# Cross-attention and MoE block on one core: the order of all loads remade, weights from a second queue, output weights folded in the first batch

## Chip, core and metric

One NeuronCore of one Trainium2 chip runs the whole kernel in one launch. The metric is the device time of an execution in microseconds; lower is better.

## What is computed

For each of 16 batches, 56 rows of x (width 128) attend, with 16 heads, to 1500 rows of a context; then a small self-attention and a mixture of 8 experts follow. All is float32. The part that the change touches:

```python
q = einsum('...i,hio->...ho', layernorm(x), Wq)          # 16 heads of 64
k = einsum('...i,hio->...ho', ctx, Wk)
v = einsum('...i,hio->...ho', ctx, Wv)
logits = einsum('...ihj,...khj->...hik', q, k) * scale + where(mask, 0, -inf)
out = einsum('...hij,...jhk->...ihk', softmax(logits), v)
x = x + out.reshape(..., H * DV) @ Wo
x = x + ffn(layernorm(x))      # rmsnorm, 16-head self-attention, top-2 of 8 experts
```

## The kernel before

**Folded weights.** Per head, Wq and Wk are multiplied once into a 128x128 matrix (`a_w`), and Wv and Wo into another (`b_w`), by `fold_weights` on TensorE (PE): four groups of four heads each, `which` 0 for query and key, 1 for value and output. ScalarE (ACT) copies each group out of PSUM (`take_weights`). So scores are taken directly between folded queries and the raw context, and the weighted context is projected by `b_w`.

**Tiles.** A batch has 16 heads x 56 rows = 896 score rows: 7 tiles of 128 rows. A tile is scored in 3 chunks of 500 columns (21 chunks a batch), each with three matmuls, since every float32 operand is split in a high and a low fp32r part (`kT_hi`, `kT_lo`, `q_hi`, `q_lo`, `v_hi`, `v_lo`, `p_hi`, `p_lo`). ACT makes the high part; the low part is a subtraction, on GpSimd (POOL) for keys and values (L1251, L1245), on VectorE (DVE) for queries and weights of the softmax.

**A tile's way.** The mask (uint8, 187.5 KB) is loaded into one of three buffers; POOL turns it into a bias (`mask_bias`, L1259, two buffers); PE scores (`score`, L372 to L374, two PSUM banks); DVE adds the bias and takes a minimum (`mask_scores`, L942); ACT takes exponentials (L693); DVE inverts the sum (L955); POOL normalises (L1266). `step(b)` then runs 24 units: unit u transposes 125 columns of the tiles of batch b (`turn`, L385), scores chunk u of batch b + 1, and weighs the values of unit u - 2 (`weigh`, L400 to L402). Even steps also project the pair of batches before (`project`) and fold the queries of the next pair (`fold_queries`) in units 21 to 23. Batch 0's scores run ahead of step 0, with no transposing or weighing beside them.

**Orders.** Each engine's program is written out by hand, and engines meet in semaphores. All loads are issued by SyncE (SP) in one order and wait there for their buffer. `load_keys(b)` waits for the low part of keys b - 1, `load_values(b)` for the low part of values b - 1 (one raw buffer each), `load_mask(n)` for the bias of mask n - 3. The order at the start is x, wq, wk, identity, keys 0, masks 0 to 2, wv, wo, values 0, masks 3 to 6, keys 1, twelve small weights of the later stages; then for each b keys b + 2, values b + 1 and the seven masks of batch b + 1. The weights lie in 64 partitions each (heads' width), values in 125, x in 56, everything else large in 128.

Of the kernel before, what the change touches and what calls it, by code (L numbers as in the profile page):

```python
# [5 lines left out]
ALU = mybir.AluOpType  # L6
# [35 lines left out]
ROW2 = 64  # L42
# [20 lines left out]
FOLD_ORDER = (3, 0, 1, 2)  # L63
FOLD_AT = (21, 21, 22, 23)
PROJECT_AT = (4, 5, 6, 7)
HEADS_OUT = H // len(PROJECT_AT)
# [5 lines left out]
def xattn_ffn_kernel(nc: bass.Bass, t, out):  # L72

    ctx, cross, attention, folding = ExitStack(), ExitStack(), ExitStack(), ExitStack()
    with ctx:
# [15 lines left out]
        def sem(name):  # L91
            return ctx.enter_context(nc.semaphore(name))
# [34 lines left out]
        p_hi = [sb(f"p_hi{i}", [KT, 512], F32R) for i in range(NP)]  # L127
        p_lo = [sb(f"p_lo{i}", [KT, 512], F32R) for i in range(NP)]
        o_pair = sb("o_pair", [D, H, 128])

        w_left = early("w_left", [2 * DH, H, D])
        w_right = early("w_right", [2 * DH, H, D])
        wq, wv, wk, wo = w_left[0:DH], w_left[DH:2 * DH], w_right[0:DH], w_right[DH:2 * DH]
        xn = early("xn", [128, PAIRS, D])
# [69 lines left out]
        s_o_set = sem("s_o_set")  # L204
        s_fold = sem("s_fold")
        s_folded = sem("s_folded")
        s_xn = sem("s_xn")
# [63 lines left out]
        @block.sync  # L271
        def _(sp):
            sp.wait_ge(s_set, 1)
            for half in range(2):
                sp.dma_start(x_rows[ROW2 * half:ROW2 * half + SQ, :, :],
                             t["x"].rearrange("(t two) q d -> two q t d", two=2)[half]).then_inc(s_x, 16)
            for w, name in ((wq, "wqT"), (wk, "wkT")):
                sp.dma_start(w, t[name]).then_inc(s_wqk, 16)
            sp.dma_start(ident[:], t["ident"]).then_inc(s_const, 16)

            def load_keys(b):
                if b:
# [12 lines left out]

            load_keys(0)
            for n in range(RAW_MASKS):
                load_mask(n)
            for w, name in ((wv, "wvT"), (wo, "wo")):
                sp.dma_start(w, t[name]).then_inc(s_wvo, 16)  # L300
            load_values(0)
            for n in range(RAW_MASKS, TILES):
                load_mask(n)
            load_keys(1)
            for n, w in attn_w.items():
                sp.dma_start(w[:], t[f"attn_{n}"]).then_inc(s_small, 16)
            for c, name in ((router, "router"), (ln_w, "ln_w"), (cos_t, "cos"), (sin_t, "sin"),
                            (head_sel, "head_sel"), (v_sel, "v_sel")):
                sp.dma_start(c[:], t[name]).then_inc(s_small, 16)
            for b in range(B - 1):  # L310
                if b + 2 < B:
                    load_keys(b + 2)
                load_values(b + 1)
                for n in range(TILES * (b + 1), TILES * (b + 2)):
                    load_mask(n)

            sp.wait_ge(s_o, 2 * B - 2)
            for c, name in ((causal_f, "causal"), (rank_tri, "rank_tri"), (expert_sel_f, "expert_sel")):
# [15 lines left out]
        def _(pe):  # L334
            banks = scores + outT

            def fold_weights(which, g):

                w1, w2, loaded = ((wq, wk, s_wqk), (wv, wo, s_wvo))[which]
                pe.wait_ge(loaded, 32)  # L340
                if which:
                    pe.wait_ge(s_folded, len(banks) + g - 1 if g >= 2 else g + 3)
                o = banks[2 + g % 2] if which else banks[g]
                for k in range(HEADS_FOLD):
                    mm = nc.tensor.matmul(o[:, k * D:(k + 1) * D], w1[:, HEADS_FOLD * g + k, :],
                                          w2[:, HEADS_FOLD * g + k, :], start=True, stop=True)
                mm.then_inc(s_fold, 1)
# [67 lines left out]
            def step(b):  # L415

                last = b == B - 1
                for u in range(UNITS):
# [3 lines left out]
                    if UNITS * b + u >= LAG:  # L422
                        weigh(UNITS * b + u - LAG)
                    if b % 2 == 0 and b and u in PROJECT_AT:
                        project(b // 2 - 1, PROJECT_AT.index(u))
# [26 lines left out]

            for g in range(len(banks)):
                fold_weights(0, g)
# [12 lines left out]
            for d in range(CHUNKS):  # L467
                score(0, d)
                if d in (8, 11, 14, 17):
                    fold_weights(1, (8, 11, 14, 17).index(d))  # L470
            for b in range(B):
# [183 lines left out]
        def _(act):  # L655
            banks = scores + outT

            def take_weights(which, g):

                act.wait_ge(s_fold, len(banks) * which + g + 1)  # L660
                rows = slice(HEADS_FOLD * g, HEADS_FOLD * (g + 1))
                if which:
                    nc.scalar.copy(b_w[:, rows, :], banks[2 + g % 2][:]).then_inc(s_folded, 1)
                else:
                    nc.scalar.activation(a_w[:, rows, :], banks[g][:], ACT.Copy, scale=-SCALE).then_inc(s_folded, 1)
# [53 lines left out]
            def step(b):  # L719
                last = b == B - 1  # L720
                for u in range(UNITS):
                    high_part(UNITS * b + u)
                    if u == LAG and b:
                        take_output(b - 1, 1)
                    if u == NT + LAG:
                        take_output(b, 0)
# [12 lines left out]

            for g in range(len(banks)):  # L740
                take_weights(0, g)
# [4 lines left out]
            for i in range(TILES):  # L746
                if 3 <= i:
                    take_weights(1, i - 3)
                exponentials(0, i)
                if i == 0:  # L750
                    for c in range(2):
                        split_values(0, c)
                if i == 4:
                    for c in range(2):
                        split_keys(1, c)
# [119 lines left out]
        def _(dve):  # L875
# [41 lines left out]
            for half in range(2):  # L917
                dve.wait_ge(s_xT, half + 1)
                nc.vector.tensor_copy(xnT[:, 4 * half:4 * half + 4, :], pT[half][:]).then_inc(s_xT_used, 1)

            def split_queries(pair, k):

# [7 lines left out]
            def mask_scores(b, d):  # L930
# [4 lines left out]
                if c == 0:  # L935
                    dve.wait_ge(s_bias, n + 1)
                    if n in (7, 8, 9, 10):
                        dve.wait_ge(s_folded, 2 * len(scores + outT))
                    if n >= SLOTS:
# [299 lines left out]
        def _(pool):  # L1239
            nc.gpsimd.memset(o_pair[:], 0.0).then_inc(s_o_set, 1)  # L1240

            def split_values(b, c):
# [25 lines left out]
            def step(b):  # L1268
                for u in range(UNITS):
# [128 lines left out]
```

## Time and profile before

| | us |
|---|---|
| median of 3 runs | 981.68 (976.41 to 984.66) |
| the profiled execution | 974.78 |
| its span, by the profile | 973.0 |

The page of the profile describes one execution: busy times by engine, the chain of work that ended last, and the costliest groups of instructions. Further views of its trace are the timeline, the chain in order of time, the waits of an engine by releaser, and tables of busy time, granted clock and DMA traffic by stretch. L942 is line 942 of the kernel. Times are from the start of the span.

### The profile page before, as it was taken

The numbers are of one execution on the slowest core, as the hardware profiler recorded it, in microseconds if no ns is written. First come the engines' busy times: TensorE is split into PE (matmuls) and PEld (weight loads), VectorE is DVE, ScalarE is ACT, GpSimd is POOL, SyncE is SP. The second block draws the span as 40 slices with busy tenths as digits, with TensorE's granted clock in tenths as the row PEclk, the third lists the DMA queues.
The fourth block names the chain that finished last, engine by engine and source line by source line (L and its number), as shares of the span: only waits on it lengthen the run. The fifth ranks groups of instructions, "written<-read, shape, count | busy, mean of one in ns | idle before, by whom it ended". The sixth has DMA issues, their size and how long they took to land.

```text
span 973.0 us, 14594 instructions
## 1 busy us (share of the span) xinstructions
PE 894.8 (92%) x5008; PEld 767.1 (79%) x5008; DVE 666.4 (68%) x1773; ACT 558.8 (57%) x1022; POOL 563.1 (58%) x372
## 2 busy tenths in 40 slices
PE   4849999999999999999999998999998689799997
PEld 4638988898898889889888987988885446678886
DVE  3617775777577567757766774776678658689886
ACT  2525675667567566757656674666463125366664
POOL 2746674746658574755766484666450516177664
PEclk9968999999999999999999999999999979799999
DMA  7322212122122212212221222211111000110100
GB/s 190 91 87 59 70 56 81 45 82 83 37 89 63 80 41 81 73 55 87 57 72 56 80 59 69 64 56 56 32 30 48 1 0 14 44 48 11 57 1 20
DMA packets 26053, 56.61 MB, mean 58 GB/s; under 512 B 3420, under 2 KB 20556, under 8 KB 25724
## 3 DMA queue, kind: packets, MB, share of 16 engines
q1 hardware_dynamic: 25980, 55.68, 19.2%
q8 instruction: 40, 0.66, 0.3%
q14 instruction: 33, 0.27, 0.1%
HBM read 55.22 MB, written 0.46 MB: 57 GB/s over the span
## 4 chain that ended last, share of the span: by engine, by line
PE 84%; DVE 7%; issue 4%; POOL 2%; DMA 1%; ACT 1%; SPq 0%; POOLq 0%; DVEq 0%; ACTq 0%
PE pT L385 15%; PE scores L372 8%; PE outT L400 8%; PE scores L373 8%; PE outT L402 8%; PE scores L374 8%; PE outT L401 8%; PE misc L357 3%; PE misc L410 3%; PE scores L607 2%; PE misc L525 1%; PE pT L618 1%; PE pT L619 1%; PE pT L620 1%; PE scores L608 1%
## 5 line engine op out<-in xcount | busy, mean ns | idle before, releaser
L960 DVE TENSOR_TENSOR p_lo<-pT,p_hi 125x512 fp32r<-125x512 f32 (+1 forms) x384 | 239.0, 623 | 168.8 <-ACT p_hi L702 165.8
L702 ACT CAST p_hi<-pT 125x512 fp32r<-125x512 f32 (+1 forms) x384 | 203.6, 533 | 262.1 <-PE pT L385 262.0
L1259 POOL TENSOR_SCALAR bias_rows<-raw_mask 128x1500 bf16<-128x1500 uint8 x112 | 161.4, 1442 | 241.7 <-DMA raw_mask<-in_mask 127.3
L942 DVE CUSTOM_DVE_ANT_0 p_rows<-scores,bias_rows 128x500 f32<-128x500 f32 x336 | 224.9, 670 | 49.3 <-issue 22.2
L385 PEld LDWEIGHTS pT<-ident,p_rows 128*125 128x125 f32 x1344 | 201.3, 189 | 30.6 <-DVE p_lo L960 11.1
L385 PE MATMUL pT<-ident,p_rows 128*125 128x128 f32 x1344 | 215.4, 277 | 5.7 <-DVE p_lo L960 5.7
L372 PE MATMUL scores<-kT_hi,q_hi 128*128 128x500 f32 x336 | 161.4, 480 | 33.0 <-DVE min_part L942 27.0
L693 ACT ACTIVATE p_rows<-p_rows,min_all 128x1500 f32<-128x1500 f32 x112 | 173.9, 1553 | 12.5 <-DVE min_all L950 12.2
L1266 POOL TENSOR_SCALAR p_rows<-p_rows,inv 128x1500 f32<-128x1500 f32 x112 | 170.4, 1524 | 16.4 <-DVE inv L955 9.1
L400 PE MATMUL outT<-p_hi,v_hi 125*128 125x512 f32 (+1 forms) x384 | 148.2, 386 | 0.1
L402 PE MATMUL outT<-p_hi,v_lo 125*128 125x512 f32 (+1 forms) x384 | 141.7, 369 | 0.0
L401 PE MATMUL outT<-p_lo,v_hi 125*128 125x512 f32 (+1 forms) x384 | 141.4, 368 | 0.0
L373 PE MATMUL scores<-kT_hi,q_lo 128*128 128x500 f32 x336 | 132.7, 395 | 0.0
L374 PE MATMUL scores<-kT_lo,q_hi 128*128 128x500 f32 x336 | 132.6, 395 | 0.0
L1328 POOL TENSOR_TENSOR act_lo<-act_f,act_hi 128x448 fp32r<-128x448 f32 x56 | 77.5, 1398 | 45.6 <-ACT act_hi L835 44.3
L372 PEld LDWEIGHTS scores<-kT_hi,q_hi 128*128 128x128 f32 x336 | 64.7, 192 | 39.3 <-DVE min_part L942 32.2
L401 PEld LDWEIGHTS outT<-p_lo,v_hi 125*128 125x128 f32 x384 | 73.9, 192 | 12.2
L400 PEld LDWEIGHTS outT<-p_hi,v_hi 125*128 125x128 f32 x384 | 72.9, 190 | 12.7 <-DVE p_lo L960 0.4
L402 PEld LDWEIGHTS outT<-p_hi,v_lo 125*128 125x128 f32 x384 | 72.8, 190 | 8.6
L374 PEld LDWEIGHTS scores<-kT_lo,q_hi 128*128 128x128 f32 x336 | 64.5, 192 | 13.3
L1251 POOL TENSOR_TENSOR kT_lo<-raw_kT,kT_hi 128x750 fp32r<-128x750 f32 x32 | 57.7, 1806 | 17.9 <-ACT kT_hi L672 17.9
L373 PEld LDWEIGHTS scores<-kT_hi,q_lo 128*128 128x128 f32 x336 | 65.9, 196 | 0.2
(182 smaller groups left out, 1201.9 us busy)
## 6 DMA issues: line engine op xcount, KB each, us to landing
raw_mask<-in_mask SPq DMA_DIRECT2D x112, 187.5 KB, 2.5
raw_kT<-in_ctxT SPq DMA_DIRECT2D x16, 750.0 KB, 4.2
raw_v<-in_ctx SPq DMA_DIRECT2D x16, 750.0 KB
up_raw<-in_w_up SPq DMA_DIRECT2D x4, 896.0 KB, 4.6
down_raw<-in_w_down SPq DMA_DIRECT2D x4, 448.0 KB, 5.5
w_left<-in_wqT SPq DMA_DIRECT2D x1, 512.0 KB, 6.4
w_right<-in_wkT SPq DMA_DIRECT2D x1, 512.0 KB, 8.3
w_left<-in_wvT SPq DMA_DIRECT2D x1, 512.0 KB, 11.6
```

Source lines behind the costliest of these rows:

```text
L372: nc.tensor.matmul(o, q_hi[q][:, i, :], kT_hi[q][:, ks], start=True, stop=False)
L373: nc.tensor.matmul(o, q_lo[q][:, i, :], kT_hi[q][:, ks], start=False, stop=False)
L374: nc.tensor.matmul(o, q_hi[q][:, i, :], kT_lo[q][:, ks], start=False, stop=True).then_inc(s_scores, 1)
L385: mm = nc.tensor.transpose(pT[n % 2][0:KT, i * TR:(i + 1) * TR], p_rows[slot][:, j * KT:(j + 1) * KT], ident[:])
L400: nc.tensor.matmul(o, v_hi[q][:, vs], p_hi[w][:, 0:cols], start=(j == 0), stop=False)
L401: nc.tensor.matmul(o, v_hi[q][:, vs], p_lo[w][:, 0:cols], start=False, stop=False)
L402: nc.tensor.matmul(o, v_lo[q][:, vs], p_hi[w][:, 0:cols], start=False, stop=(j == NT - 1)).then_inc(s_pv, 1)
L693: nc.scalar.activation(p[:], p[:], ACT.Exp, scale=-1.0, bias=min_all[:, n:n + 1], accum_out=den[:, n:n + 1]).then_inc(s_exp, 1)
L702: nc.scalar.copy(p_hi[n % NP][:, 0:cols], pT[n % 2][0:KT, 0:cols]).then_inc(s_p_hi, 1)
L942: nc.vector.tensor_tensor_reduce(out=p_rows[n % SLOTS][:, c * CH:(c + 1) * CH], in0=scores[g % 2][0:TR, 0:CH], in1=bias_rows[n % MASKS][:, ...
L960: nc.vector.tensor_tensor(p_lo[n % NP][:, 0:cols], pT[n % 2][0:KT, 0:cols], p_hi[n % NP][:, 0:cols], ALU.subtract).then_inc(s_p_lo, 1)
L1266: nc.gpsimd.tensor_scalar(p[:], p[:], inv[:, n:n + 1], 1.0, ALU.mult, ALU.mult).then_inc(s_p, 1)
```

## The change

- SP's order becomes x, identity, keys 0, masks 0 to 2, values 0, masks 3 and 4, keys 1, masks 5 to 9, wv and wo, keys 2, values 1, mask 10, the twelve small weights. Then in step b's loop come seven masks, from number 7(b + 1) + 4 on, with keys b + 3 ahead of the fifth and values b + 2 ahead of the seventh.
- wq and wk are rearranged on the host by groups, so that each half (groups 3 and 0, then 1 and 2) spreads over 128 partitions; four loads of 256 KB each, issued by ACT as its first instructions. Folding goes in the order 3, 0, 1, 2; groups 1 and 2 wait for the second half.
- wv and wo get a buffer of their own (where `o_pair` comes to lie later), also over 128 partitions. They are folded in step 0, units 4, 6, 8 and 10, instead of in batch 0's scores, into the `misc` banks.
- POOL's clear of `o_pair` moves from the start to unit 12 of step 0 and covers 8 of 128 columns.
- The low parts of keys 0 and 1 move from POOL to DVE. POOL's order in batch 0 is new: two biases, the low parts of values 0, then biases one tile further ahead.

```diff
             for half in range(2):
                 sp.dma_start(x_rows[ROW2 * half:ROW2 * half + SQ, :, :], ...)
-            for w, name in ((wq, "wqT"), (wk, "wkT")):
-                sp.dma_start(w, t[name]).then_inc(s_wqk, 16)
             sp.dma_start(ident[:], t["ident"]).then_inc(s_const, 16)
...
             load_keys(0)
             for n in range(RAW_MASKS):
                 load_mask(n)
-            for w, name in ((wv, "wvT"), (wo, "wo")):
-                sp.dma_start(w, t[name]).then_inc(s_wvo, 16)
             load_values(0)
-            for n in range(RAW_MASKS, TILES):
+            for n in range(RAW_MASKS, RAW_MASKS + 2):
                 load_mask(n)
             load_keys(1)
+            for n in range(RAW_MASKS + 2, TILES + RAW_MASKS):
+                load_mask(n)
+            for k, name in enumerate(("wvT", "wo")):
+                sp.dma_start(w_vo[:, k], t[name]).then_inc(s_wvo, 16)
+            load_keys(2)
+            load_values(1)
+            load_mask(TILES + RAW_MASKS)
...
             for b in range(B - 1):
-                if b + 2 < B:
-                    load_keys(b + 2)
-                load_values(b + 1)
-                for n in range(TILES * (b + 1), TILES * (b + 2)):
-                    load_mask(n)
+                for k in range(TILES):
+                    if k == 4 and b + 3 < B:
+                        load_keys(b + 3)
+                    if k == 6 and b + 2 < B:
+                        load_values(b + 2)
+                    if TILES * (b + 1) + RAW_MASKS + 1 + k < TILES * B:
+                        load_mask(TILES * (b + 1) + RAW_MASKS + 1 + k)
...
             def fold_weights(which, g):
-                w1, w2, loaded = ((wq, wk, s_wqk), (wv, wo, s_wvo))[which]
-                pe.wait_ge(loaded, 32)
+                part, rows = g in (1, 2), slice(DH * (g >= 2), DH * (g >= 2) + DH)
+                w1, w2 = (w_vo[:, 0], w_vo[:, 1]) if which else (w_q, w_k)
                 if which:
-                    pe.wait_ge(s_folded, len(banks) + g - 1 if g >= 2 else g + 3)
-                o = banks[2 + g % 2] if which else banks[g]
+                    pe.wait_ge(s_wvo, 32)
+                    if g >= 2:
+                        pe.wait_ge(s_folded, len(banks) + g - 1)
+                else:
+                    pe.wait_ge((s_wqk, s_wqk2)[part], 32)
+                o = misc[g % 2] if which else banks[g]
...
+                    if b == 0 and u in WEIGHTS_FOLD_AT:
+                        fold_weights(1, WEIGHTS_FOLD_AT.index(u))
...
             for d in range(CHUNKS):
                 score(0, d)
-                if d in (8, 11, 14, 17):
-                    fold_weights(1, (8, 11, 14, 17).index(d))
...
+            for part, loaded in enumerate((s_wqk, s_wqk2)):
+                act.dma_start(w_q[:, part], t["wqT"][:, part]).then_inc(loaded, 16)
+                act.dma_start(w_k[:, part], t["wkT"][:, part]).then_inc(loaded, 16)
+            for g in FOLD_ORDER:
                 take_weights(0, g)
...
             for i in range(TILES):
-                if 3 <= i:
-                    take_weights(1, i - 3)
-                exponentials(0, i)
                 if i == 0:
                     for c in range(2):
                         split_values(0, c)
+                exponentials(0, i)
...
+            def split_first_keys(b, c):
+                dve.wait_ge(s_kT_hi, 2 * b + c + 1)
+                nc.vector.tensor_tensor(kT_lo[b][:, ks], raw_kT[:, ks], kT_hi[b][:, ks], ALU.subtract)
+            for c in range(2):
+                split_first_keys(0, c)
...
             invert(0, TILES - 1)
+            for c in range(2):
+                split_first_keys(1, c)
...
+                    if b == 0 and u == WEIGHTS_FOLD_AT[-1] + 2:
+                        pool.wait_ge(s_folded, 2 * len(scores + outT))
+                        nc.gpsimd.memset(o_pair[:, :, SQ:ROW2], 0.0).then_inc(s_o_set, 1)
...
-            for c in range(2):
-                split_keys(0, c)
             mask_bias(0)
             mask_bias(1)
+            for c in range(2):
+                split_values(0, c)
             for i in range(TILES):
-                if i + 2 < TILES:
-                    mask_bias(i + 2)
-                if i == 2:
-                    for c in range(2):
-                        split_values(0, c)
-                if i == 6:
-                    for c in range(2):
-                        split_keys(1, c)
+                if i == 0:
+                    mask_bias(2)
+                if i + 3 < TILES:
+                    mask_bias(i + 3)
+                elif i == TILES - 3:
+                    mask_bias(TILES)
                 normalise(i)
-            mask_bias(TILES)
```

## Rows read from the trace of the kernel before

**Rows 1.** Page, busy us by engine (share of the span) and instructions.
```profile
PE 894.8 (92%) x5008; PEld 767.1 (79%) x5008; DVE 666.4 (68%) x1773; ACT 558.8 (57%) x1022; POOL 563.1 (58%) x372
```

**Rows 2.** Stretches: length, busy by engine (PE, PEld, DVE, ACT, POOL), PEclk, DMA.
```profile
45.00:65.00 20.00, 11.78 (x44) 9.05 (x42) 5.34 (x18) 8.23 (x13) 13.41 (x9) 0.74 0.19 58
...
165.00:365.00 200.00, 196.30 (x1164) 175.29 (x1163) 135.73 (x391) 128.99 (x233) 129.39 (x84) 0.99 0.22 64
```

**Rows 3.** Chain that ended last, in order of time: start, us, what.
```profile
3.47 8.27 DMA w_right<-in_wkT
...
61.79 10.06 issue
...
75.83 0.43 PE outT L400
...
77.11 0.85 PE pT L385 x4
...
79.36 0.44 PE pT L385 x4
...
81.18 0.44 PE pT L385 x4
...
155.66 2.16 issue
```

**Rows 4.** Timeline of the first 61 us: start, us, engine, line, what [idle before].
```profile
11.52 2.13 DVE L914 TENSOR_SCALAR xn<-x_rows,moments,nrm 128x128 f32<-128x128 f32 x8
...
18.91 1.97 PE L459 MATMUL pT<-ident,xn 128*128 128x128 f32 x8
...
29.32 0.67 DVE L942 CUSTOM_DVE_ANT_0 p_rows<-scores,bias_rows 128x500 f32<-128x500 f32 x1
...
36.16 1.16 PE L345 MATMUL outT<-w_right,w_left 64*128 64x128 f32 x8
...
36.26 0.68 DVE L942 CUSTOM_DVE_ANT_0 p_rows<-scores,bias_rows 128x500 f32<-128x500 f32 x1 [0.25 <-PE scores L374]
...
40.89 3.62 POOL L1245 TENSOR_TENSOR v_lo<-raw_v,v_hi 125x768 fp32r<-125x768 f32 x2
...
54.28 0.68 DVE L942 CUSTOM_DVE_ANT_0 p_rows<-scores,bias_rows 128x500 f32<-128x500 f32 x1 [0.41 <-PE scores L374]
...
56.87 0.17 DVE L955 RECIPROCAL inv<-den 128x1 f32<-128x1 f32 x1 [1.64 <-ACT p_rows L693]
...
60.36 0.78 PE L372 MATMUL scores<-kT_hi,q_hi 128*128 128x500 f32 x1 [5.67 <-POOL kT_lo L1251]
```

**Rows 5.** Waits of PE in 115 to 765 us: us in total, times, longest.
```profile
PE scores L372 <- DVE min_part L942: 14.6, 7, 3.3
```

**Rows 6.** Timeline at the end of step 1.
```profile
146.59 0.28 SPq L289 DMA_DIRECT2D raw_v<-in_ctx  x1
...
156.25 1.44 POOL L1259 TENSOR_SCALAR bias_rows<-raw_mask 128x1500 bf16<-128x1500 uint8 x1 [8.18 <-DMA raw_mask<-in_mask]
```

**Rows 7.** Transfers by stretch: length, PEclk, busy share of 16 DMA engines, GB/s.
```profile
4.00:5.00 1.00, 1.00 1.20 294
...
10.00:11.00 1.00, 1.00 1.10 216
13.00:14.00 1.00, 1.00 1.08 399
...
67.00:72.00 5.00, 0.56 0.31 125
```

**Rows 8.** A us after the first stall: length, PE busy, PEclk, DMA share, GB/s.
```profile
160.00:161.00 1.00, 1.00 (x6) 0.50 0.00 0
```

**Rows 9.** Page, costliest groups: busy us and mean ns of one | idle before.
```profile
L1259 POOL TENSOR_SCALAR bias_rows<-raw_mask 128x1500 bf16<-128x1500 uint8 x112 | 161.4, 1442 | 241.7 <-DMA raw_mask<-in_mask 127.3
...
L1266 POOL TENSOR_SCALAR p_rows<-p_rows,inv 128x1500 f32<-128x1500 f32 x112 | 170.4, 1524 | 16.4 <-DVE inv L955 9.1
```

**Rows 10.** Line 1164: duration ns min/median/max.
```profile
L1164 DVE TENSOR_TENSOR up_lo<-up_raw,up_hi x6: 1079/1340/1981, 857.1 to 921.2; 128x896 fp32r<-128x896 f32 x6
```

More of the change, by code:

```diff
@@ L64 @@
 FOLD_AT = (21, 21, 22, 23)
+WEIGHTS_FOLD_AT = (4, 6, 8, 10)
 PROJECT_AT = (4, 5, 6, 7)
@@ L128, in xattn_ffn_kernel @@
         p_lo = [sb(f"p_lo{i}", [KT, 512], F32R) for i in range(NP)]
+        w_vo = early("w_vo", [2 * DH, 2, 2, HEADS_FOLD, D])
+        folding.close()
         o_pair = sb("o_pair", [D, H, 128])
-        w_left = early("w_left", [2 * DH, H, D])
-        w_right = early("w_right", [2 * DH, H, D])
-        wq, wv, wk, wo = w_left[0:DH], w_left[DH:2 * DH], w_right[0:DH], w_right[DH:2 * DH]
+        w_q = early("w_q", [2 * DH, 2, HEADS_FOLD, D])
+        w_k = early("w_k", [2 * DH, 2, HEADS_FOLD, D])
         xn = early("xn", [128, PAIRS, D])
@@ L205, in xattn_ffn_kernel @@
         s_fold = sem("s_fold")
+        s_wqk2 = sem("s_wqk2")
         s_folded = sem("s_folded")
@@ L337, in fold_weights @@
             def fold_weights(which, g):
-                w1, w2, loaded = ((wq, wk, s_wqk), (wv, wo, s_wvo))[which]
-                pe.wait_ge(loaded, 32)
+                part, rows = g in (1, 2), slice(DH * (g >= 2), DH * (g >= 2) + DH)
+                w1, w2 = (w_vo[:, 0], w_vo[:, 1]) if which else (w_q, w_k)
                 if which:
-                    pe.wait_ge(s_folded, len(banks) + g - 1 if g >= 2 else g + 3)
-                o = banks[2 + g % 2] if which else banks[g]
+                    pe.wait_ge(s_wvo, 32)
[4 more added lines that the diff above has]
+                o = misc[g % 2] if which else banks[g]
                 for k in range(HEADS_FOLD):
-                    mm = nc.tensor.matmul(o[:, k * D:(k + 1) * D], w1[:, HEADS_FOLD * g + k, :],
-                                          w2[:, HEADS_FOLD * g + k, :], start=True, stop=True)
+                    mm = nc.tensor.matmul(o[:, k * D:(k + 1) * D], w1[rows, part, k, :], w2[rows, part, k, :],
+                                          start=True, stop=True)
                 mm.then_inc(s_fold, 1)
@@ L451, in query_key @@
                                  hT[:, 512 * c:512 * c + 512], start=True, stop=True).then_inc(s_qk, 1)
-            for g in range(len(banks)):
+            for g in FOLD_ORDER:
                 fold_weights(0, g)
@@ L658, in take_weights @@
             def take_weights(which, g):
-                act.wait_ge(s_fold, len(banks) * which + g + 1)
+                act.wait_ge(s_fold, len(banks) + g + 1 if which else FOLD_ORDER.index(g) + 1)
                 rows = slice(HEADS_FOLD * g, HEADS_FOLD * (g + 1))
                 if which:
-                    nc.scalar.copy(b_w[:, rows, :], banks[2 + g % 2][:]).then_inc(s_folded, 1)
+                    nc.scalar.copy(b_w[:, rows, :], misc[g % 2][:]).then_inc(s_folded, 1)
                 else:
@@ L724, in step @@
                         take_output(b - 1, 1)
+                    if b == 0 and u in WEIGHTS_FOLD_AT:
+                        take_weights(1, WEIGHTS_FOLD_AT.index(u))
                     if u == NT + LAG:
@@ L738, in step @@
                                 take_queries(b // 2 + 1, k)
-            for g in range(len(banks)):
+            for part, loaded in enumerate((s_wqk, s_wqk2)):
+                act.dma_start(w_q[:, part], t["wqT"][:, part]).then_inc(loaded, 16)
+                act.dma_start(w_k[:, part], t["wkT"][:, part]).then_inc(loaded, 16)
+            for g in FOLD_ORDER:
                 take_weights(0, g)
@@ L919, in _ @@
                 nc.vector.tensor_copy(xnT[:, 4 * half:4 * half + 4, :], pT[half][:]).then_inc(s_xT_used, 1)
+            def split_first_keys(b, c):
+                dve.wait_ge(s_kT_hi, 2 * b + c + 1)
+                ks = slice(c * KH, (c + 1) * KH)
+                nc.vector.tensor_tensor(kT_lo[b][:, ks], raw_kT[:, ks], kT_hi[b][:, ks], ALU.subtract) \
+                    .then_inc(s_kT_lo, 1)
+            for c in range(2):
+                split_first_keys(0, c)
             def split_queries(pair, k):
@@ L937, in mask_scores @@
                     if n in (7, 8, 9, 10):
-                        dve.wait_ge(s_folded, 2 * len(scores + outT))
+                        dve.wait_ge(s_xT, 2)
                     if n >= SLOTS:
@@ L1239, in _ @@
         def _(pool):
-            nc.gpsimd.memset(o_pair[:], 0.0).then_inc(s_o_set, 1)
             def split_values(b, c):
@@ L1366, with by_groups @@
                            np.tile(np.arange(SQ).reshape(TILES, REST), (1, 2))], axis=1)
+    def by_groups(w):
+        w = w.reshape(DH, H // HEADS_FOLD, HEADS_FOLD, D)
+        return c(np.concatenate([w[:, [0, 1]], w[:, [3, 2]]], axis=0))
     turned = np.arange(D) // DA * DA + (np.arange(D) + DA // 2) % DA
@@ L1372 @@
         "mask": c(c(mask_BxSxS2_bf1).view(np.uint8)[:, rows]).reshape(B * TILES, TR, SK),
-        "wqT": c(np.asarray(L0_xattn_Wq).transpose(2, 0, 1)),
-        "wkT": c(np.asarray(L0_xattn_Wk).transpose(2, 0, 1)),
-        "wvT": c(np.asarray(L0_xattn_Wv).transpose(2, 0, 1)),
-        "wo": c(np.asarray(L0_xattn_Wo).reshape(H, DH, D).transpose(1, 0, 2)),
+        "wqT": by_groups(np.asarray(L0_xattn_Wq).transpose(2, 0, 1)),
+        "wkT": by_groups(np.asarray(L0_xattn_Wk).transpose(2, 0, 1)),
+        "wvT": by_groups(np.asarray(L0_xattn_Wv).transpose(2, 0, 1)),
+        "wo": by_groups(np.asarray(L0_xattn_Wo).reshape(H, DH, D).transpose(1, 0, 2)),
         "attn_q": c(L0_ffn_wq),
```

## Prediction

> **What bounds the kernel now.** I read the page first. TensorE (PE) is busy for 92% of the span, the next engine for 68% [rows 1]: time is to be had only where PE stands still or runs slowly, and work off PE counts only where PE waits for it. The busy time by stage says where that is: from 165 to 365 us PE is busy for 196.3 of 200 us, but from 45 to 65 us for 11.8 of 20, at a granted clock of 0.74 [rows 2]. So the change, which remakes loads, is judged at two places: the start, and the few us that are missing later.
>
> The chain of waits names the holes of the start [rows 3]: 8.3 us for the key weights (to 11.7 us), then from 61.8 us ten us of nothing, until a mask bias of GpSimd (POOL, L1259). The timeline gives the stations between [rows 4]: x is normalised at 13.65, its transposes start at 18.91, the first masking of scores (L942) is at 29.32, the last of batch 0 at 54.28, and the first score of batch 1 at 60.36, after POOL's low parts of keys 1.
>
> The later holes: in 115 to 765 us PE waits 14.6 us in 7 stalls for the first masked scores of a batch [rows 5]. One is read in the timeline [rows 6]: SP issues values at 146.59 and masks right behind them (L289, then L294); POOL sits 8.18 us for its mask and computes the bias from 156.25 to 157.69, and the chain has a hole of 2.16 us from 155.66 [rows 3]. Why the mask takes over 9 us is in the transfers [rows 7]: at 67 to 72 us, when values alone move, the engines' share is 0.31 and the rate 125 GB/s, so 750 KB take 6.1 us, and a mask behind them in the same queue waits. The stall stands at the end of each step without query folding (every second one). After four of the seven (at 159.8, 333.9, 593 and 682 us) the granted clock is 0.50, the lower of its two levels, 1.2 GHz, for 3.4 us each, having been 1.00 before PE stood idle; a slice of the first is in [rows 8].
>
> **The change part by part.** I follow the stations and sum against this execution (974.78 us, span 973.0).
>
> *Start, to the first masking (29.32).* Query and key weights now come from ScalarE's queue, from time zero, into 128 partitions rather than 64, and folding needs only the first half. Before, x (56 partitions), wq and wk moved one after the other, at 10 to 11 us at 216 GB/s with the engines' share at 1.10; keys and masks, into 128 partitions, moved at 13 to 14 us at 399 GB/s with the share at 1.08 [rows 7]. So 512 KB cost 1.3 us at the better rate, 3.5 at half of the 294 GB/s of 4 to 5 us, and I let the first half land at about 7 us, not 11.7. The four groups took 7.1 us (11.74 to 18.91 [rows 3, 4]), so they end near 14. The other condition is x, normalised at 13.65 [rows 4]; with its transfer shared I allow 1 to 2 us more, about 15. Transposes near 15 instead of 18.91: 4.0 us saved. Bounds: 1 us (x and weights slow each other down) and 6 (both arrive as if alone). Low parts of keys 0 move from POOL to VectorE (DVE), which waits there for queries anyway: nothing.
>
> The Trainium skill, "DMA: Bandwidth & Descriptors", section "Issuing engines are not separate DMA queues", says that starting transfers from several engines at once saves only the time to initiate them. No row of this kernel shows two queues. By that rule alone the term would be about 1.5 us (the key weights were issued at 3.47 [rows 3], ScalarE can begin near 2) instead of 4.0, and the sum 2.5 us higher: inside the forecast's range, with one chance in three.
>
> *Batch 0's scores (29.32 to 54.28 + 0.7 = 55.0: 25.6 us).* PE loses four output-weight folds (36.16 to 37.24 is one: 1.1 us each, 4.4). POOL's low parts of the values (3.62 us, at 40.89, in the middle of the tiles [rows 4]) move ahead of bias 2. DVE and PE alone need 0.87 us a chunk (29.32 to 36.26 holds eight), 18.3 for 21. POOL: the v_lo pair ends 3.9 us after the first masking, then five biases and three normalisations (1.44 and 1.52 us [rows 9], 12.3 us with gaps), then the last tile's 2.4: 18.6. I take 18.6: 7.0 saved. Bounds: 4.4 (only the folds leave) and 7.3 (POOL hidden).
>
> *Last masking to the first score of batch 1.* Before, 5.4 us: last exponential, reciprocal (56.87), then POOL's kT_lo. Now DVE does both halves after the reciprocal. No row has this shape; the nearest is L1164 [rows 10], 896 columns in 1.08 to 1.98 us, thus 0.90 to 1.66 for 750. I take 0.95, near the quick end, because DVE has nothing else to do there, and keep 1.66 for the range, because POOL works beside it. Two are 1.9, and the stretch is 4.0: 1.4 saved; bounds 0 and 1.5. Behind them on DVE stands only the low part of the first transposed tile.
>
> *First score of batch 1 to the first `weigh` (60.36 to 75.83: 15.5 us).* Before, masks 7 to 9 stood in SP's queue behind keys 2 (which wait for kT_lo of keys 1) and values 1. Now masks to number 9 are loaded during batch 0, so the bias of tile 7 is ready before its scores. Left are three scores and two turns. By the chain [rows 3] a matmul of 512 columns takes 0.43 us at half clock and four transposes 0.85, later 0.44; so a score of three matmuls of 500 is 1.26 us, a turn 0.85, and 0.65 and 0.44 at full clock. PE has idled 4 us, so it starts at half clock, and keeps that for as long as after the stalls (3.4 us [rows 8]) or a little more. That makes 4.7: 10.8 saved. Before, the clock was still low from 75.83 to 78: another 1.0.
>
> *Folds put into step 0.* There PE is the bound (units of 1.82 us, 79.36 to 81.18 [rows 3], all PE), so four folds cost 4.4. ScalarE's four copies and POOL's small clear of o_pair at unit 12 have idle time around them; if the clear came late, ScalarE's output copy would wait under 1 us. SP's twelve small loads now stand between masks 10 and 11, and mask 11 is wanted three tiles after the bias that frees its buffer: nothing.
>
> *The seven stalls.* In the new order a batch's first mask is the fourth of the step before, ahead of that step's keys and values, about twelve units early. The bias then waits for nothing but its buffer, and PE's 14.6 us go. With them go four stretches of 3.4 us at half clock, which cost half: 6.8. Next late would be the bias of the batch's second tile: behind two normalisations it is ready about 1 us before its scores (an estimate from the bias and normalisation times [rows 9]). 21.4 saved; bounds 14.6 (the clock still falls for another reason) and 21.4.
>
> Sum: 4.0 + 7.0 + 1.4 + 10.8 + 1.0 - 4.4 + 21.4 = 41.2 us, so 933.6 in this execution's terms. The median of the runs shown is 981.68, 6.9 above it. Three stalls without a fall of the clock are 5.1 us that other executions may well have paid and that would vanish too; I take the middle of +1.8 and +6.9: **938 us**.
>
> **Rivals.**
> - *Only the start gains.* The seven stalls have another cause than the mask's place, say POOL's queue. For it: the chain writes them as "issue". Against: POOL itself waits for the DMA, 8.18 us [rows 6]. 41.2 - 21.4 = 19.8 saved: 955.0, on the median's scale 962.
> - *Only the stalls go.* Batch 0 turns on something new, such as x held up behind the weights, or DVE's subtractions running against POOL at 1.66 us. The start's 19.8 is lost: 953.4, about 958 on the median's scale.
> - *The loads move, and PE does not notice*: the first tile of a batch then waits for a slot or a normalisation. Within 1% of 981.7. Against: nothing else of POOL or DVE ends at 157.8.
> - *Slower.* SP now waits inside each step for POOL's low parts of keys and values before it may issue the next mask, and the mask behind values (number 17 of step 0, then every seventh) again stands behind 6.1 us on 0.31 of the engines. If each came too late for its tile, 14 steps would stall. The old latency (146.59 to 156.25, 9.7 us) leaves it there about 7 us before POOL wants it at unit 6 of the next step; it would have to be 10 us later than that, 2.9 us of stall in each of 14 steps, to eat the 41 us, and beyond 11 us it makes the kernel slower by over 1%: 992 or more. No row shows such a delay.
>
> **How the numbers follow.** Forecast 0.72; only the start 0.12; only the stalls 0.07; not noticed 0.05; slower 0.04. Over or under 1% is about what a measurement of this kernel can tell from no change: faster 0.91, same 0.05, slower 0.04. The forecast's own range: with every term at its better bound (6 + 7.3 + 1.5 + 11.8 - 4.4 + 21.4 = 43.6, and a median no higher than the profile) 931, and 3 us below it if PE also warms up earlier at the start; with every term at its worse bound (1 + 4.4 + 0 + 11.8 - 4.6 + 14.6 = 27.2, and the median's whole 6.9) 954.5. So 928 to 955; it leaves out the rivals and a little of the forecast, about 2 in 10 or slightly more.
>
> **What would show it.** Right: L459 near 15 us; the first score of batch 1 near 48 us; no DMA wait of POOL before a bias in the steps; "scores L372 <- min_part" in 115 to 765 us near zero; granted clock 1.00 throughout 165 to 565. Wrong at the start: L459 at 18 or later (the queues share), or DVE's kT_lo above 1.5 us. Wrong at the stalls: POOL's wait for raw_mask is gone and PE's wait is still there. Should SP's waits on kT_lo or v_lo come just ahead of masks that POOL waits for, the slower rival is at work.

## The result, and the profile after

The median went from 980.02 us (976.41 to 984.66, 4 runs) to **938.26 us** (935.38 to 945.28, 4 runs): a ratio of 0.9582, 95% interval 0.9513 to 0.9650. The forecast was 938.0. Run again beside the last experiments, the ratio was 0.9626 (0.9571 to 0.9680). The profiled execution after took 935.38 us, its span is 933.5; that is 39.5 us below the span before, where the steps of the forecast added up to 41.2.

First the page after: busy time by engine, the bias group of GpSimd (POOL) with its idle time and what ended most of it, and the second DMA queue, which is ScalarE's (ACT's).

```profile
PE 883.4 (95%) x5008; PEld 757.7 (81%) x5008; DVE 671.8 (72%) x1777; ACT 559.0 (60%) x1022; POOL 556.7 (60%) x368
...
q10 hardware_dynamic: 576, 1.05, 0.4%
...
L1286 POOL TENSOR_SCALAR bias_rows<-raw_mask 128x1500 bf16<-128x1500 uint8 x112 | 161.4, 1441 | 157.6 <-DVE min_part L969 141.5
```

L1286 answers to L1259 of [rows 9]: POOL no longer waits mostly for masks (127.3 us before) but for DVE to give back a bias buffer, and PE's waits below show that this costs it nothing. PE's busy time fell by 11.4 us though it executes the same 5008 instructions; most of the difference is time at half clock. Three stretches after, in the columns of [rows 2]:

```profile
45.00:65.00 20.00, 15.94 (x80) 13.04 (x81) 11.46 (x30) 8.90 (x15) 11.11 (x8) 0.91 0.62 195
165.00:365.00 200.00, 200.00 (x1204) 179.68 (x1203) 142.25 (x412) 133.33 (x251) 131.06 (x86) 1.00 0.22 69
...
98.00:724.24 626.24, 618.64 (x3676) 548.83 (x3674) 446.42 (x1294) 403.63 (x740) 393.64 (x254) 1.00 0.21 64
```

From 165 to 365 us PE now fills 200.0 of 200 us at full clock. The third stretch runs from the first turn of step 1 to the first score of the small self-attention; the same stretch of the kernel before is:

```profile
114.40:763.20 648.80, 626.58 (x3674) 554.23 (x3673) 446.09 (x1294) 403.78 (x740) 396.19 (x256) 0.99 0.21 62
```

Standing still went from 22.2 to 7.6 us, which is the 14.6 of [rows 5]; busy time fell by 7.9 for the same matmuls; the four stretches of 3.4 us at half clock that the prediction names account for 6.8 of these. PE's waits after, in 99 to 726 us, no longer name the first masked scores:

```profile
PE pT L399 <- DVE p_lo L987: 5.7, 7, 1.6
PE misc L424 <- DVE qT L1038: 1.7, 1, 1.7
```

The start is read from the chain of waits after (start, us, what), beside [rows 3]:

```profile
2.43 7.33 DMA x_rows<-in_x
...
12.35 1.35 DVE nrm L907
13.93 1.29 DVE nrm L911
16.84 2.14 DVE xn L931 x8
...
50.39 0.49 PE scores L386
...
55.17 0.24 PE outT L414
...
59.53 1.08 PE misc L359 x8
60.61 0.63 PE pT L399 x4
...
98.06 0.44 PE pT L399 x4
```

The hole of 8.3 us for the key weights is gone, and another of 7.3 us stands there: x. The timeline after has the rest, in the columns of [rows 4]:

```profile
4.97 1.43 PE L359 MATMUL outT<-w_k,w_q 64*128 64x128 f32 x5 [4.97 <-DMA w_k<-in_wkT]
...
12.22 2.97 POOL L1286 TENSOR_SCALAR bias_rows<-raw_mask 128x1500 bf16<-128x1500 uint8 x2 [11.78 <-DMA raw_mask<-in_mask]
...
17.33 2.18 PE L475 MATMUL pT<-ident,xn 128*128 128x128 f32 x8 [5.67 <-DVE xn L931]
...
27.68 0.67 DVE L969 CUSTOM_DVE_ANT_0 p_rows<-scores,bias_rows 128x500 f32<-128x500 f32 x1
...
45.84 0.68 DVE L969 CUSTOM_DVE_ANT_0 p_rows<-scores,bias_rows 128x500 f32<-128x500 f32 x1 [0.45 <-PE scores L388]
...
47.18 4.45 POOL L1293 TENSOR_SCALAR p_rows<-p_rows,inv 128x1500 f32<-128x1500 f32 x2
48.50 1.83 DVE L942 TENSOR_TENSOR kT_lo<-raw_kT,kT_hi 128x750 fp32r<-128x750 f32 x2
```

The weights are at hand at 4.97 us, but PE, its folds done, then waits 5.67 us for normalised x. From these stations, with 763.2 before and 724.2 after for the first score of the self-attention:

| stretch | before to after, us | saved | forecast |
|---|---|---|---|
| start to first masking | 29.32 to 27.68 | 1.6 | 4.0 |
| first to last masking of batch 0 | 24.96 to 18.16 | 6.8 | 7.0 |
| last masking to first score of batch 1 | 6.08 to 4.55 | 1.5 | 1.4 |
| first score to first `weigh` | 15.47 to 4.78 | 10.7 | 10.8 |
| first `weigh` to first turn of step 1 | 38.54 to 42.89 | -4.4 | -3.4 |
| step 1 to the self-attention | 648.8 to 626.2 | 22.7 | 21.4 |
| self-attention and experts | 209.8 to 209.3 | 0.5 | 0 |

### The profile page after: what moved, and what is told of

Its sections match the earlier page's. It is cut to its first block, busy times and chain, and to the rows that moved or that the text cites. A ratio compares the mean times of both kernels' runs of the same rounds, so it can differ in the third digit from the quotient of the medians.

```text
span 933.5 us, 14594 instructions
## 1 busy us (share of the span) xinstructions
PE 883.4 (95%) x5008; PEld 757.7 (81%) x5008; DVE 671.8 (72%) x1777; ACT 559.0 (60%) x1022; POOL 556.7 (60%) x368
## 4 chain that ended last, share of the span: by engine, by line
PE 87%; DVE 8%; POOL 2%; issue 1%; ACT 1%; DMA 1%; POOLq 0%; SPq 0%; DVEq 0%; ACTq 0%
PE pT L399 16%; PE outT L414 8%; PE outT L416 8%; PE outT L415 8%; PE scores L386 8%; PE scores L388 8%; PE scores L387 8%; PE misc L371 3%; PE misc L424 3%; PE scores L621 2%; PE misc L539 1%; PE pT L632 1%; PE pT L633 1%; PE pT L634 1%; PE scores L622 1%
## 5 line engine op out<-in xcount | busy, mean ns | idle before, releaser
L1286 POOL TENSOR_SCALAR bias_rows<-raw_mask 128x1500 bf16<-128x1500 uint8 x112 | 161.4, 1441 | 157.6 <-DVE min_part L969 141.5
L399 PEld LDWEIGHTS pT<-ident,p_rows 128*125 128x125 f32 x1344 | 198.5, 187 | 30.3 <-DVE p_lo L987 11.1
L386 PE MATMUL scores<-kT_hi,q_hi 128*128 128x500 f32 x336 | 159.1, 474 | 5.7 <-DVE kT_lo L942 4.1
L387 PE MATMUL scores<-kT_hi,q_lo 128*128 128x500 f32 x336 | 130.8, 389 | 0.0
L1272 POOL TENSOR_TENSOR v_lo<-raw_v,v_hi 125x768 fp32r<-125x768 f32 x32 | 59.0, 1846 | 12.7 <-ACT v_hi L692 12.7
```

The costliest lines, as they stand in the source:

```text
L386: nc.tensor.matmul(o, q_hi[q][:, i, :], kT_hi[q][:, ks], start=True, stop=False)
L387: nc.tensor.matmul(o, q_lo[q][:, i, :], kT_hi[q][:, ks], start=False, stop=False)
L399: mm = nc.tensor.transpose(pT[n % 2][0:KT, i * TR:(i + 1) * TR], p_rows[slot][:, j * KT:(j + 1) * KT], ident[:])
```

## The experiments

Where a median is too coarse, the table's last column is used: the time at which the profiled execution starts the first score of the self-attention (763.2 before, 724.2 after). What follows that station is the same in every kernel, yet took 207.7 to 216.2 us in these profiles. In the kernel after alone it took 209.3 in one execution and 214.9 in another. Two stretches of each show where, in the columns of [rows 2]; the first execution:

```profile
745.00:770.00 25.00, 20.75 (x151) 14.28 (x151) 17.72 (x42) 9.05 (x16) 10.64 (x7) 1.00 0.00 1
...
800.00:830.00 30.00, 27.35 (x118) 21.91 (x117) 23.70 (x37) 17.45 (x32) 16.92 (x13) 0.86 0.00 1
```

and the second, of the same kernel:

```profile
745.00:770.00 25.00, 20.78 (x115) 14.00 (x115) 14.02 (x31) 6.09 (x11) 7.40 (x5) 0.80 0.00 1
...
800.00:830.00 30.00, 23.09 (x101) 18.72 (x102) 23.23 (x57) 14.93 (x27) 13.05 (x10) 0.80 0.00 1
```

At a granted clock of 0.80 instead of 1.00, 115 matmuls are done in the first stretch where 151 were. So medians that are some 5 us apart tell little; the station tells more.

| kernel | median, us (range) | ratio to before, 95% | station, us |
|---|---|---|---|
| after, run again | 939.52 (937.59 to 941.88) | 0.9626 (0.9571 to 0.9680) | 724.4 |
| loop order alone | 955.86 (954.13 to 959.29) | 0.9794 (0.9691 to 0.9898) | 740.3 |
| values ahead of the first mask | 981.12 (975.53 to 989.77) | 1.0059 (1.0011 to 1.0106) | 766.0 |
| keys, values, then the first mask | 966.35 (958.72 to 967.44) | 0.9872 (0.9803 to 0.9941) | 748.2 |
| masks 7 to 9 behind values 1 | 952.60 (947.26 to 957.82) | 0.9756 (0.9632 to 0.9881) | 739.7 |
| weights from SP | 935.71 (932.12 to 939.45) | 0.9584 (0.9472 to 0.9696) | 721.6 |
| POOL waits for x normalised | 934.66 (933.18 to 935.62) | 0.9560 (0.9492 to 0.9629) | 724.2 |
| both of these | 939.79 (932.92 to 940.08) | 0.9616 (0.9563 to 0.9668) | 722.0 |
| low parts of keys 1 on POOL | 940.01 (937.49 to 941.15) | 0.9616 (0.9557 to 0.9674) | 729.5 |
| folds back in batch 0 | 940.30 (936.27 to 946.16) | 0.9627 (0.9555 to 0.9698) | 724.1 |

**The loop order alone**, put into the kernel before; its start stays as it was:

```diff
+            load_keys(2)
+            load_values(1)
+            for n in range(TILES, TILES + RAW_MASKS + 1):
+                load_mask(n)
             for b in range(B - 1):
-                if b + 2 < B:
-                    load_keys(b + 2)
-                load_values(b + 1)
-                for n in range(TILES * (b + 1), TILES * (b + 2)):
-                    load_mask(n)
+                for k in range(TILES):          # as in the kernel after
+                    ...
```

> The kernel before with only the loop of SyncE's loads as changed (keys 2, values 1 and masks 7 to 10 behind the small weights, then the interleaved order); weights, folds and low parts as before. Theory: the start is as before, hole included (first weighing near 76 us), the seven stalls are gone; 980.0 - 22.7 = about 957 us, 955 to 960. Rival (the stalls go only when GpSimd has also been relieved): still 14 us of PE waits, over 972 us.

Measured: 955.86. The chain keeps the hole of the start ([rows 3] has it as 10.06 us), and the wait for masked scores is gone:

```profile
61.76 10.26 issue
72.07 1.45 POOL bias_rows L1265
```

PE's only wait in 80 to 730 us (us, times, longest) is now one that the kernel after has too:

```profile
PE pT L391 <- DVE p_lo L966: 5.7, 7, 1.6
```

The station moves from 763.2 to 740.3, by 22.9 us, which is the 22.7 of the stretch after. So the steady part of the gain comes from the loop's order alone. That leaves 16.1 of the 39.0 us to the start, where the table has 16.2; no run has the new start with the old loop.

**Values ahead of the first mask again**, the kernel after with one number changed:

```diff
-                    if k == 6 and b + 2 < B:
+                    if k == 3 and b + 2 < B:
                         load_values(b + 2)
```

> The changed kernel with one line moved: in the loop of SyncE's loads, values b + 2 are issued ahead of the fourth mask of a step (the next batch's first) instead of ahead of the seventh. Theory (the mask stood behind 6.1 us of values in one queue): the seven stalls come back, PE waits about 14.6 us for scores L386 behind the first masking in 80 to 730 us, the granted clock falls to 0.50 after some of them, GpSimd waits some 8 us for raw_mask once a step; time about 958 to 961 us (938.3 + 20 to 23). Rival (it was GpSimd's queue, or the order of keys, not the place of values): 937 to 940 us and no stalls.

Measured: 981.12, within 1% of the kernel before: the gain is gone. PE's and POOL's waits in 80 to 770 us (us, times, longest):

```profile
PE scores L386 <- DVE min_part L969: 25.8, 10, 4.4
...
POOL bias_rows L1286 <- DMA raw_mask<-in_mask: 135.1, 14, 10.7
```

The mechanism is the expected one, its size nearly double: the station is 41.8 us later than in the kernel after, where a time 20 to 23 us longer was expected. The wait makes 25.8 of this; PE's busy time for the same matmuls makes 15.5 more (634.17 us in 98.50 to 766.03, 618.64 after), with the granted clock at 0.50 after some of the stalls. The timeline and the transfers say why:

```profile
132.22 0.28 SPq L292 DMA_DIRECT2D raw_v<-in_ctx  x1
132.54 0.33 SPq L297 DMA_DIRECT2D raw_mask<-in_mask  x1
132.91 0.43 SPq L287 DMA_DIRECT2D raw_kT<-in_ctxT  x1
...
143.73 1.44 POOL L1286 TENSOR_SCALAR bias_rows<-raw_mask 128x1500 bf16<-128x1500 uint8 x1 [10.03 <-DMA raw_mask<-in_mask]
```

```profile
135.00:140.00 5.00, 5.00 (x33) 4.42 (x31) 3.06 (x10) 3.67 (x7) 0.00 (x0) 1.00 1.01 237
141.00:146.00 5.00, 1.25 (x9) 1.03 (x7) 0.70 (x3) 1.26 (x4) 2.18 (x2) 1.00 0.28 110
```

The mask is issued 0.3 us after the values and used 11.2 us later. In the kernel before, the masks behind the values of [rows 6] are issued here:

```profile
146.92 1.32 SPq L294 DMA_DIRECT2D raw_mask<-in_mask  x3
```

The first is used at 156.25, so 9.3 us later (the prediction's 9.7 counts from the values), and the mask is now 1.9 us slower. In between the engines are at 1.01, by their place in the queue with values and keys together, and from 141 us at 0.28, near the 0.31 that values alone have in [rows 7]. Before, the keys had gone ahead; here they follow, and the reading is that they share the engines that the values need.

**Keys, values, then the first mask** separates the two: the keys go first, as before the change.

```diff
-                    if k == 4 and b + 3 < B:
+                    if k == 2 and b + 3 < B:
                         load_keys(b + 3)
-                    if k == 6 and b + 2 < B:
+                    if k == 3 and b + 2 < B:
                         load_values(b + 2)
```

> As e1_values_ahead, but keys b + 3 are issued one mask earlier, ahead of the third mask of a step, so that in a step's end values and then masks stand in the queue and nothing large behind them, as in the kernel before. Theory (in e1 the mask landed 11.2 us after its issue, not 9.3, because keys issued 0.7 us later shared the engines with the values): the mask lands about 9.3 us after its issue, about seven stalls of 2 us, time 957 to 962 us. Rival (values ahead cost this much by themselves, and the seven stalls before were mild for another reason): 975 us or more, like e1.

Measured: 966.35; three of the four executions lie above the expected 957 to 962, the profiled one, 958.72, in it. PE's wait is back at what [rows 5] has (14.6, 7), and the mask is used 9.0 us after its issue, where 9.3 was expected:

```profile
PE scores L386 <- DVE min_part L969: 13.7, 7, 2.7
```

```profile
133.20 16.96 SPq L297 DMA_DIRECT2D raw_mask<-in_mask  x6
...
142.21 1.44 POOL L1286 TENSOR_SCALAR bias_rows<-raw_mask 128x1500 bf16<-128x1500 uint8 x1 [7.86 <-DMA raw_mask<-in_mask]
```

The station is 24.0 us later than after, 17.8 earlier than with values ahead of keys. Of the 24.0, 2.6 arise before step 1, where x landed late again, and 21.4 in the stretch of the stalls (before: 22.7). The mask's place behind values makes the stalls of before; keys behind it make them larger.

**Masks 7 to 9 behind keys 2 and values 1**, a change of the start alone:

```diff
-            for n in range(RAW_MASKS + 2, TILES + RAW_MASKS):
+            for n in range(RAW_MASKS + 2, TILES):
                 load_mask(n)
...
             load_values(1)
-            load_mask(TILES + RAW_MASKS)
+            for n in range(TILES, TILES + RAW_MASKS + 1):
+                load_mask(n)
```

> The changed kernel with masks 7 to 9 issued behind keys 2 and values 1 again, as they stood before; all else as changed. Theory: the hole of ten us before the first maskings of batch 1 comes back: first weighing near 66 us instead of 55, granted clock low on both sides of the hole, time 10 to 13 us above the changed kernel, 948 to 951 us. Rival (something else, such as the low part of keys 1, would hold batch 1 anyway): under 3 us above.

Measured: 952.60, above the expected 948 to 951; the station is 15.5 us later, of which 2.1 lie ahead of the first masking (29.80), as x landed at 11.57 us. The chain shows the hole of [rows 3] again, before the first masking of batch 1:

```profile
56.19 9.50 issue
65.69 0.68 DVE p_rows L970
```

**The four weight pieces from SP**, behind x, in place of ScalarE's queue:

```diff
+            for part, loaded in enumerate((s_wqk, s_wqk2)):      # SP, behind x
+                sp.dma_start(w_q[:, part], t["wqT"][:, part]).then_inc(loaded, 16)
+                sp.dma_start(w_k[:, part], t["wkT"][:, part]).then_inc(loaded, 16)
...
-                act.dma_start(w_q[:, part], t["wqT"][:, part]).then_inc(loaded, 16)
-                act.dma_start(w_k[:, part], t["wkT"][:, part]).then_inc(loaded, 16)
```

> The changed kernel, but the four pieces of query and key weights are issued by SyncE right behind x, none by ScalarE. Theory (x lands at 9.8 us instead of before because two queues share the engines, and x is what the start waits for): x lands near 6.7 us, its normalisation ends before GpSimd's first biases, transposes of x at 14 to 15 us instead of 17.3, time 2 to 3 us below the changed kernel, 935 to 936. Rival (the weights' landing sets the start): the halves land at 9 and 10.5 us, transposes at 16.5 or later, time within 1 us of the changed kernel or above it.

Measured: 935.71; the station is 2.6 us earlier than in the kernel after, the first masking 3.0 us (24.7). Its chain:

```profile
2.42 3.85 DMA x_rows<-in_x
...
6.30 1.65 DVE stats L927 x8
...
11.08 4.69 DVE xn L931 x8
```

x lands at 6.3 instead of 9.8 us. The eight normalisations take 4.69 us instead of 2.14, because POOL's first two biases run beside them (12.18 to 15.18); with POOL made to wait as well, below, they take 2.14 again.

**POOL waits for x normalised** before its first two biases, alone and together with the edit above:

```diff
+            pool.wait_ge(s_xn, PAIRS)
             mask_bias(0)
             mask_bias(1)
```

> The changed kernel; GpSimd waits until x is normalised (s_xn) ahead of its first two mask biases. Theory (two small operations of DVE, L907 and L911, took 1.34 and 1.28 us instead of 0.17 because each ran beside a bias of GpSimd): both take 0.17 us, transposes of x 2.2 us earlier than in the changed kernel, first masking 2 us earlier, time 2 us less, 936. Rival (DVE was late by itself, by its own chain of dependent operations): the two stay above 1 us and nothing moves.

> The kernel after with both edits at the start: the four weight pieces behind x on SP's queue, none from ScalarE's, and POOL begins the mask biases only once the eight pairs of x are normalised. With x landed at about 6.3 (as with one queue before) and VectorE without POOL beside it, the transposes of x begin at about 13 to 14 and the first two biases stand two bias times later than now, still ahead of the first masking. Theory (start is set by x's landing and by VectorE's normalising, each paying only until the weights or the first masks are late): first masking 3 to 4 us earlier than in the kernel after, 933 to 935. Rival (the weights or the first bias are then last): first masking within 1 us of the kernel after, 937 to 939.

Measured: 934.66 and 939.79. Alone, VectorE's (DVE's) slow instructions are gone as expected (L907 0.18 us, not 1.35), but x landed at 12.0 us in that profile, so that normalising began where it did in the kernel after (16.82 for 16.84):

```profile
2.43 9.58 DMA x_rows<-in_x
...
14.60 0.18 DVE nrm L907
...
16.82 2.14 DVE xn L931 x8
```

From x's landing to PE's first transpose it is 5.3 us here (to 17.31), where the kernel after has 7.6 (9.78 to 17.33): with two queues the wait is worth the 2.2 us of the theory, and x's lateness hid them. Together, normalising ends at 13.25, and now the weights are last:

```profile
3.34 5.11 DMA w_k<-in_wkT
...
14.32 1.91 PE pT L478 x8
```

The transposes come at 14.32, against 13.85 without POOL's wait. The first masking is 3.0 us earlier than after, as the theory had it, but with the weights from SP alone it is as early: what is last then is what the rival named, and with one queue POOL's wait is worth nothing (stations 722.0 and 721.6). None of the three medians stands apart from the 938 of the kernel after, so that a version faster than it is shown by the station alone, and only for the weights from SP.

**The low parts of keys 1 back on POOL**, behind its last bias:

```diff
-            for c in range(2):
-                split_first_keys(1, c)          # DVE
...
+                if i == TILES - 1:
+                    for c in range(2):
+                        split_keys(1, c)        # POOL, ahead of the last normalisation
```

> The changed kernel with the low part of keys 1 back on GpSimd, ahead of its last normalisation of batch 0. Theory (DVE's two halves of 0.93 us start right after the last reciprocal; GpSimd is busy with normalisations until about 51 and needs 3.6): first score of batch 1 near 54.8 instead of 50.4, time 3.5 to 4.5 us above the changed kernel, 942. Rival (batch 1 waits for something else there): under 1 us.

Measured: 940.01. PE waits 7.4 us for them, instead of 4.1 for DVE's; here the wait of this run, then that of the kernel after:

```profile
PE scores L386 <- POOL kT_lo L1276: 7.4, 1, 7.4
```

```profile
PE scores L386 <- DVE kT_lo L942: 4.1, 1, 4.1
```

The first score of batch 1 comes at 55.38 instead of 50.39; 1.7 us of this lie in front of the first masking (x landed late again, at 11.26), 3.3 are this edit's, a little under the expected 3.5 to 4.5.

**The folds of the output weights back in batch 0**, with their loads ahead of mask 5, and no longer in step 0:

```diff
             for d in range(CHUNKS):
                 score(0, d)
+                if d in (8, 11, 14, 17):
+                    fold_weights(1, (8, 11, 14, 17).index(d))
```

> The changed kernel with the output weights folded during batch 0's scores again (behind chunks 8, 11, 14 and 17), loaded behind keys 1; no folds in step 0. Theory (as in the prediction's sum: the folds cost PE 4.4 us wherever they stand, 5.6 measured in step 0): batch 0's scores last 4 us longer, step 0 is 5.6 shorter, time 0 to 2 us below the changed kernel, 936 to 938. Rival (in batch 0 GpSimd is now the bound and hides the folds): batch 0 as long as in the changed kernel, time 4 to 6 us below it, 932 to 934.

Measured: 940.30. First to last masking of batch 0 takes 21.95 us instead of 18.16, and step 0 is about 5.4 us shorter. The first masking is 1.5 us later in this profile, as x landed at 11.33, and the station the same (724.1). So the folds cost about 1.5 us less in batch 0 than in step 0, within the 0 to 2 that the theory allowed; the rival, that POOL hides them in batch 0, is excluded by the 3.8 us there.

## Why the prediction was right, and where it was not

*The stalls (21.4 forecast, 22.7 measured)* were the largest term and held in mechanism and size: the waits of 14.6 us went whole, and PE's busy time fell by 7.9 us, of which the half clock accounts for the 6.8 forecast; the last 1.1 are not explained. The loop order alone shows it at 22.9, and the mask's place behind the values as the cause is shown from the other side by the two experiments that put it back.

*Batch 0 (7.0; 6.8), the low parts (1.4; 1.5) and the hole before the first `weigh` (10.8; 10.7)* came as worked out. Of batch 0's 6.8, the run with the folds back gives 3.8 to them (4.4 forecast) and leaves 3.0 to POOL's order. DVE's two halves took 1.83 us together where 1.9 was allowed; with them on POOL the score is 3.3 us later, more than the 1.4 forecast, since POOL in its new order has a bias and two normalisations to do first (47.34 to 51.85 in that profile). Masks 7 to 9 are shown to be the cause of the hole by moving them back.

*The start (4.0; 1.6)* is the step that failed. The prediction put the weights' first half at 7 us and normalised x at about 15. The weights came sooner, at 4.97, and x was the late one: it landed at 9.78 instead of 6.74 ("1 to 2 us more" was allowed; it was 3.0), and then two small DVE instructions took 1.35 and 1.29 us instead of 0.18, another 2.3 us that no term held. Normalising ended at 18.98, not at 15. The runs show both causes: with the weights in SP's queue x lands at 6.3, and with POOL made to wait the slow instructions are gone.

The Trainium skill, "DMA: Bandwidth & Descriptors", section "Issuing engines are not separate DMA queues", by which several issuing engines save only the time to start the transfers, was given one chance in three with 1.5 us for this term. That 1.6 was measured is luck: the weights came 6.8 us sooner than before, 3.1 of them by the second queue (8.10 from SP's, where they are issued from 2.87 us on; ScalarE issues them from 0.73), and x and the two slow instructions took most of it back. In the kernel after the weights are issued ahead of x (1.96), in SP's queue behind it, so no run tells whether the second queue or this order makes x late.

Nor is the 1.6 steady. Four experiments that keep this start (keys before values, masks 7 to 9 behind, keys 1 on POOL, folds back) had x at 11.0 to 11.6 us in their profiles, transposes of x at 18.6 to 19.2, which is the prediction's sign of queues that share, and the first masking at 29.2 to 29.8: no gain over 29.32. With one queue the first masking comes at 24.7, 4.6 us ahead of the kernel before: the second queue, used in this order, did not bring the gain but took some of it.

*The folds in step 0* were a little dearer: -4.4 us for the stretch with the clock's 1.0 in it, so about 5.4 against 4.4. In the chain a fold is 1.08 us and the turn behind it 0.63 instead of 0.44, so 1.27 for each, 5.1 for four. The 0.19 at each turn was not counted.

*Rivals.* "Only the start" and "only the stalls" are excluded by the loop order alone, which gives 22.9 of the 39 us and leaves 16.1 to the start. The slower rival did not come: POOL waits for a mask once after, at the start (11.8 us). But one half of its mechanism, a mask that is late behind values, exists and is cheap to call up: with values ahead of a batch's first mask (k == 3) the kernel took 981.12. The prediction counted on slack for the mask behind the values; the run puts a batch's first mask there, which has none, and the whole gain is gone.

The sum was nearer than its terms: the start and the folds fell 3.3 us short, the stalls and the tail brought 1.8 back. The median agreed with the forecast to 0.3 us, and that is luck too: the steps brought 1.7 us less than forecast, while the median lay 2.9 above the profiled execution where 4.4 had been allowed, and executions of one kernel differ by 5 us after the station.

## What to carry to other kernels

In a queue with one order, place each small, urgent transfer ahead of a large one that moves at a low rate; values three masks earlier in the loop, ahead of a batch's first mask, cost 41.8 us here, more than the whole change brought. When a load moves to a second queue, ask which transfer of the first is now late: against all in SP's queue the weights came 3.1 us sooner (4.97 for 8.10), x 3.5 later (9.78 for 6.30), and x set the end. Where executions of one kernel differ by as much as an edit is worth, compare a station that lies ahead of the stretch in which they differ.

## What was not expected of the hardware

**DVE stands still beside a POOL instruction.** At 12.35 us L907 (8 columns) took 1.34 us and ended within 0.1 us of POOL's first bias (12.22, 1.44 us each); L911 took 1.28 and ended so with the second; the instructions between and behind took 0.17. With the weights from SP it hit two of the normalisations, 4.69 us for eight instead of 2.14. The other way round, POOL's two normalisations took 4.45 us at 47.18, not the 3.0 that two cost elsewhere, while DVE's two subtractions of 1.83 us ran. The Trainium skill, "SBUF — State Buffer", section "Who interferes with whom", says that the two engines share a pair of ports, which DVE needs for a second input in SBUF or in a two-port mode, that whoever comes first holds it for the whole instruction and that the other then blocks. These rows agree: DVE's stretched instructions end where POOL's do.

**x's landing is uncertain with two queues at the start.** It came at 9.3 and 9.8 us in two profiles of the kernel after (9.8 to 12.0 had been expected of the second), at 12.0 with POOL's wait, which issues no load, and at 9.9 to 11.6 in the five other profiles with two queues; with one queue at 6.3 in both profiles, and at 6.7 and 6.6 with the start of before. Why it varies stays open.
